# Expert numbers loaded into registers without a second range check, VectorE's four with two instructions

**Profiler page.** How to read it: one execution, slowest core, us unless ns; L and a number is a source line. 1 busy time by engine, 2 the same in 40 slices (tenths; PEclk the granted TensorE clock), 3 DMA queues, 4 the chain that set the end, 5 groups by cost and what they waited for, 6 DMA issues and landing times. The chain is left out here.

```text
span 1493.6 us, 38696 instructions
## 1 busy us (share of the span) xinstructions
PE 1414.9 (95%) x11154; PEld 1253.3 (84%) x11155; DVE 1129.8 (76%) x2689; ACT 1017.0 (68%) x3145; POOL 439.5 (29%) x528
## 2 busy tenths in 40 slices
PE   7899999999999999999999999999869999999886
PEld 6888899989999999999999999999757777777765
DVE  4777778878787887878888787887767767776676
ACT  4666677777777777777777777777755555555586
POOL 0222222323322233233233322323223443444100
PEclk9899999999999999999999999999979999999999
DMA  5955665566666555666655566665524322222897
GB/s 179 264 135 133 145 149 137 130 141 155 162 156 155 139 130 136 155 158 160 156 144 130 134 156 156 161 158 132 142 73 137 136 96 81 77 71 66 306 381 300
DMA packets 141802, 228.28 MB, mean 153 GB/s; under 512 B 18356, under 2 KB 34740, under 8 KB 141748
## 3 DMA queue, kind: packets, MB, share of 16 engines
q1 hardware_dynamic: 133300, 210.86, 54.6%
q10 hardware_dynamic: 8448, 16.78, 2.9%
HBM read 88.10 MB, written 38.80 MB: 85 GB/s over the span
## 5 line engine op out<-in xcount | busy, mean ns | idle before, releaser
L269 POOL TENSOR_TENSOR prob<-prob,norm 128x512 f32<-128x512 f32 x256 | 266.3, 1040 | 745.7 <-DVE norm L373 745.7
L302 ACT ACTIVATE prob<-logits,neg_max 128x128 f32<-128x128 f32 x1024 | 398.2, 393 | 86.0 <-DVE neg_max L362 86.0
L43 PE MATMUL bank<-hT_hi,w_hi 128*128 128x256 f32 x1024 | 303.9, 297 | 8.0 <-ACT v L326 5.4
L43 PE MATMUL bank<-hT_hi,w_lo 128*128 128x256 f32 x1024 | 293.4, 286 | 0.0
L43 PE MATMUL bank<-hT_lo,w_hi 128*128 128x256 f32 x1024 | 293.1, 286 | 0.0
L357 DVE SCALAR_TENSOR_TENSOR logits<-scores_ps,adj 128x512 f32<-128x512 f32 x256 | 176.7, 690 | 110.0 <-PE scores_ps L421 107.0
L309 ACT ACTIVATE probT<-probT_ps 128x512 f32<-128x512 f32 x256 | 152.7, 596 | 103.5 <-PE probT_ps L428 99.1
L43 PEld LDWEIGHTS bank<-hT_hi,w_hi 128*128 128x128 f32 x1024 | 199.6, 195 | 16.0 <-issue 7.7
L43 PEld LDWEIGHTS bank<-hT_lo,w_hi 128*128 128x128 f32 x1024 | 199.7, 195 | 0.0
L43 PEld LDWEIGHTS bank<-hT_hi,w_lo 128*128 128x128 f32 x1024 | 199.4, 195 | 0.0
L302 ACT ACTIVATION_READ_ACCUMULATOR prob<-logits,neg_max 128x1 f32 x1024 | 194.3, 190 | 0.0
(11 more groups left out here) (133 smaller groups left out, 2788.3 us busy)
## 6 DMA issues: line engine op xcount, KB each, us to landing
stack<-qk SPq DMA_DIRECT2D x768, 128.0 KB, 2.5
x_in<-in_x SPq DMA_DIRECT2D x32, 512.0 KB, 4.4
x_res<-in_x SPq DMA_DIRECT2D x64, 256.0 KB, 3.0
x_dram<-x_res SPq DMA_DIRECT2D x64, 256.0 KB, 2.5
x_in<-x_dram SPq DMA_DIRECT2D x32, 512.0 KB, 3.7
y<-outs ACTq DMA_DIRECT2D x16, 1024.0 KB, 10.5
w_hi<-x_dram SPq DMA_DIRECT2D x7, 1024.0 KB, 12.3
out_dram<-outs SPq DMA_DIRECT2D x20, 256.0 KB, 2.0
```

The costliest lines, as they stand in the source:

```text
L43: last = nc.tensor.matmul(out, a, b, start=(n == 0), stop=(n == len(terms) - 1))
L269: nc.gpsimd.tensor_tensor(prob[:, slot], prob[:, slot], norm[:, slot].unsqueeze(2).to_broadcast([N, R, N]), ALU.mult).then_inc(normed, 1)
L302: last = nc.scalar.activation(prob[:, slot, r], logits[:, slot, r], ACT.Exp, bias=neg_max[:, slot, r:r + 1], accum_out=row_sum[:, slot, r: ...
```

**Old kernel.**

| what | value |
|---|---|
| median of 3 runs | 1494.19 us (1493.53 to 1496.65) |
| the profiled execution | 1495.77 us, span 1493.6 us |
| TensorE busy | 1414.9 us (95%) |
| VectorE, ScalarE, GpSimd busy | 1129.8, 1017.0, 439.5 us |
| group loop of the expert layer | from about 1107 us to 1390 us |
| final loop | from 1401.7 us to the end |

**Task.**

```python
h = jnp.maximum(_layernorm(x, axis=-1), 0.0)
x = x + _L0_gnn_ref(h, adj, adj, L0_gnn_Wq, L0_gnn_Wk, L0_gnn_Wv, L0_gnn_Wo)
h = jnp.maximum(_layernorm(x, axis=-1), 0.0)
x = x + _L1_gnn_ref(h, adj, ...)

# _L1_gnn_ref
scores = x.mean(axis=1) @ router_w + router_b
top1 = jnp.argmax(scores, axis=-1)
W = expert_w[top1]
support = jnp.einsum('bnh,bhk->bnk', x, W)
out = jnp.einsum('bnm,bmk->bnk', adj, support)
s = jax.ops.segment_sum(out.sum(axis=1), top1, num_segments=n_exp)
ss = jax.ops.segment_sum((out * out).sum(axis=1), top1, num_segments=n_exp)
cnt = jnp.maximum(segment_sum(ones_like(top1)) * out.shape[1], 1.0)[:, None]
mean = s / cnt
var = ss / cnt - mean * mean
y = (out - mean[top1]) * rsqrt(var[top1] + 1e-5) * bn_gamma[top1] + bn_beta[top1]
return jax.nn.relu(y)
```

**Change tried.** The five places that load an expert's number call a new function, which makes the load alone: the range stays written in it, but no instruction tests it. `top1` is by its own computation a number from 0 to 3. VectorE's token E loads two neighbouring columns of one row of `top1` with one instruction, so two instructions instead of four.

```diff
+    def loaded_expert(engine, at):
+
+        return nc.values_load_multi_w_load_instructions(
+            at, engines=(engine,), min_val=0, max_val=E - 1,
+            skip_runtime_bounds_check_because="top1 is computed as a minimum with E - 1 of E plus an index from -E to 0")[1]
+
...
-                        e = pool.value_load(expert_of(group, g), min_val=0, max_val=E - 1)
+                        e, = loaded_expert(mybir.EngineType.Pool, expert_of(group, g))
...
-                e = act.value_load(expert_of(ORDER[k // G], k % G), min_val=0, max_val=E - 1)
+                e, = loaded_expert(mybir.EngineType.Activation, expert_of(ORDER[k // G], k % G))
...
                         dve.wait_ge(routed, 2 * group + 2)
-                        for of in range(G):
-                            expert[of] = dve.value_load(expert_of(group, of), min_val=0, max_val=E - 1)
+                        for row in range(2):
+                            expert[row], expert[row + 2] = loaded_expert(mybir.EngineType.DVE, top1[row:row + 1, bass.ds(2 * group, 2)])
...
-                    e = dve.value_load(expert_of(ORDER[k // G], k % G), min_val=0, max_val=E - 1)
+                    e, = loaded_expert(mybir.EngineType.DVE, expert_of(ORDER[k // G], k % G))
...
                         for of in (g, g + 1):
-                            expert[of] = pe.value_load(expert_of(group, of), min_val=0, max_val=E - 1)
+                            expert[of], = loaded_expert(mybir.EngineType.PE, expert_of(group, of))
```

**Forecast.** VectorE with its loads was taken to bound the group loop, ScalarE's sequencer the final loop. Gains 16.0 + 0.2 + 9.0 = 25.2 us off the median 1494.19 gave 1469.0 us, range 1462 to 1481.

**Outcome.** Run time went down by 1.6%.

The changed kernel takes 1468.3 us in the median of 4 runs (1464.94 to 1473.09), the kernel before in the same comparison 1495.42 (1493.53 to 1496.79). The ratio is 0.984, 95% interval 0.9814 to 0.9866: 27 us or 1.6% less. The forecast was 1469.0.

What follows compares the result with a forecast made beforehand.

Steps and rivals of the forecast that it cites:

- What bounds: Group loop: TensorE waits for VectorE with its loads, 14 pauses, 16.9 us; final loop: ScalarE's sequencer sets the pace.
- VectorE, token E: Group loop: two loads instead of four and no checks cut VectorE's idle block from 2.68 to 0.85 to 1.0 us.
- the turn falls to 17.29 - 2.68 + 0.85: Group loop: VectorE's turn falls to 15.46 us, so TensorE's 15.87 then bounds.
- a block of 1.5: Group loop: upper price of VectorE's two loads, 0.62 us each; turn 16.1 us, 0.25 left over each turn, 3.5 us.
- rival C: Group loop: another wait takes TensorE's, halving the gain to 8 us instead of 16; total 1477 us, chance 0.12.
- TensorE, token E: Group loop: TensorE's unchecked loads hide under P3; of 16.9 us of pauses 16.0 is gained, bounds 12 and 16.9.
- Final loop: Final loop: without checks ScalarE's step falls 0.17 us to 1.17, 10.7 us; 9.0 taken, bounds 3 and 11.5.
- the cap: End of final loop: queues still have 4.28 MB to move, so the end comes only 9.2 us earlier, about 1 more.
- B: Final loop: full queues keep the loop's pace, so it gains only 2.5 us; total 1475.5 us, chance 0.17.
- D: Whole change: checks gone but slower loads or fetches refill the time; within 3 us, 1493 us, chance 0.04.
- E: Group loop, VectorE: a load of two numbers costs 2.2 us, making the kernel slower, 1512 us; chance 0.03.
- Sum: Whole kernel: 16.0 group loop, 0.2 first item's checks and 9.0 final loop make 25.2 us gained.

Runs made afterwards that it cites:

- experiment 6: Changed kernel with SyncE issuing each x load ahead of the stored group's load: 1470.39 us, ratio to its before 0.9799.
- experiment 5: Final loop without expert-number loads, with a quarter of x loads, or both (span 1457.2 us), against the changed kernel; quarter of x loads in kernel before: span 1497.7 us.

**Why the prediction was right, and where its working was not.**

**What bounds.** Right: TensorE's 14 pauses held the group loop, and what ended last there was not the z_lo that the trace names. They are gone, and G fell by 17.0; I had 16.0, and 16.9 as the most. TensorE's unpaused turn is 15.68, a little under the 15.87 that I took: the 14 turns themselves are 18.4 us shorter, and the loop's start was 1.4 longer.

**VectorE, token E.** The load of two numbers cost 0.53 us, between my bounds of 0.31 and 0.62 and above the one I took. The idle time became 1.20 us, not 0.85 to 1.0. The second number costs 0.53 - 0.31 = 0.22. The figure of the Trainium skill ("Runtime: NRT & Kernel Launch", Instruction fetch mechanics), about 200 ns a register, agrees with that, and not with the 0.31 of the first. So joining the loads saved little of their own time: 4 x 0.31 - 2 x 0.53 = 0.18 us. That it still mattered (G 251.4 against 257.8) has another reason.

**The step that failed** is "the turn falls to 17.29 - 2.68 + 0.85": it changes the loads in VectorE's turn and holds the other pieces at the length they had, and for GpSimd it writes nothing. But two of these pieces depend on where GpSimd's adds fall. The turn of before held S0 inside GpSimd's add, and the candidate instruction beside another add. The change ends the first (1.19 to 0.68 us). It does not end the second: the candidate still takes 0.73 us in a steady turn, for 0.88, and 18.8 us over the whole loop, for 16.5. I had S0 in view, as a sums instruction of 1.28 us, and gave it only a part in the rival C. By the sum, a block of 1.5 would have cost 0.25 us a turn; four single loads cost 0.9. The loads' measured block alone takes 1.55 us off VectorE's turn of 17.24, which leaves 15.69, just TensorE's 15.68; the rest of VectorE's gain (0.51 for S0, 0.15 for the candidate) is room that TensorE doesn't use. So the total came out right as long as S0 was not pushed to the start of the add, and that was luck: nothing in the working looked at it, and some 0.3 us more did push it there. The four single loads came near the rival C, with a gain of 10.5 of 17.0.

The Trainium skill has a rule for this ("SBUF — State Buffer", Who interferes with whom): a VectorE instruction with two inputs in SBUF contends with a GpSimd instruction that reads SBUF, and the one issued first holds the other up. The runs agree, and give the size: VectorE's sums instruction ends 0.55 us behind GpSimd's add when it came second, and the add takes 1.33 to 1.82 us and not 1.29 when VectorE's was first (1.62 in the steady turns of the changed kernel).

**TensorE, token E.** Right in that the loads hide, and more so than written: with checks they hide as well in the steady turns. Once VectorE's loads are short, its part of the change is worth next to nothing; what it would give alone was not tried.

**Final loop.** F fell by 12.8 (10.7 forecast); ScalarE's step is 72.3 - 0.7 over 63, 1.14 us, where I had 1.17. Then 5.0 came back in R, since the queues had stores left. The net 7.8 is under my 9.0: the cap was named, and its size was off by 1.2 us. The working gave 9.2 and about 1 more, and wrote 9.0 with no reason. It also kept the queues full to the end, where they ran at 249 GB/s for the last 6 us: by an estimate from these rows that costs 6 x (1 - 249/403) = 2.3 us, and 9.2 + 1 - 2.3 = 7.9. I had not counted the order of SyncE's loads, worth 1.7 in one trace (experiment 6). B, D and E didn't come. B took the loads of up to 888 ns for the price of full queues; fuller queues did not make them longer (experiment 5), and their cause stays open.

**Sum.** 17.0 + 0.2 + 7.8 = 25.0 of the profiled stretches against 25.2. The first stretch took 2.7 us more, within its spread over all the kernels; between the medians there are 27.

**What to carry to other kernels.**

Look at an instruction's longest durations before taking an engine's turn for a sum of fixed pieces. If a VectorE instruction ends a fixed time behind another engine's in each of its slow cases, then a shift of a few tenths can win or lose a microsecond a turn, as the four single loads did here. And what sequencers do between instructions (checks of a register's range, above all) stands in no busy time: where an engine idles for "issue" again and again on the path, read its sequencer's rows.

**What the runs showed that I had not expected.**

- Two 128 x 512 adds, one on VectorE and one on GpSimd: VectorE's, alone 0.68 us, ends 0.55 us behind GpSimd's if it starts inside it, 1.81 us at most. GpSimd's own takes 1.33 to 1.82 us, not 1.29, where VectorE's was first. The candidate instruction of 2 x 4 numbers, alone 0.21 us, ends with the add (0.03 us behind at most) and takes up to 1.22 us.
- A load of one number into a register takes 0.28 to 0.31 us and one of two 0.53. Beside stores on the queues a single one often takes 0.4 to 0.9.
- Both ways to free VectorE, 1.55 us less loading or small adds on GpSimd, bring G within 2.2 us of each other (251.4, 253.6), so one stall had two remedies, each nearly enough alone.
- The first 1100 us, the same instructions in all kernels, differ by up to 8 us from one profiled execution to the next.
